# The count of keys: factor rows are stored before the waits for high parts and pointers

## What was changed

In the sync engine's program of `count_keys`, the loop that stores fetched factor rows, with its end, moves ahead of the wait for the rows of high parts and their two stores.

```diff
             for table in (t["by_dst"], t["by_src"]):
                 sp.dma_start(table[EPAD:SROWS, 0:REC], a["sentinel"]).then_inc(cleared, 16)
+            pipelined(sp, [(fe.store(sp), 0)], fe.count, 4)
+            fe.end(sp)
             sp.wait_ge(kept, 1)
             for k, table in enumerate((t["hi_src"], t["hi_dst"])):
                 sp.dma_start(table.rearrange("o (h c p) -> c (o h) p", h=2, p=P), hirow[0:HALF, k]).then_inc(cleared, 16)
-            pipelined(sp, [(fe.store(sp), 0)], fe.count, 4)
-            fe.end(sp)
             sp.wait_ge(pointed, 6)
             sp.dma_start(t["ptr"].rearrange("(h p l) o -> p h (l o)", h=2, p=P), jump[:, :, :]).then_inc(cleared, 16)
```

## The program it belongs to

```python
edge_index = jnp.stack([src, dst])
h = jnp.maximum(_layernorm(x, axis=-1), 0.0)
x = x + _L0_gnn_ref(h, edge_index, ...)
...
# third layer: receivers = dst
x_i = variables[senders]
x_j = factors[receivers]
x = jnp.concatenate([x_i, x_j], axis=-1)
msg = jax.nn.relu(x @ Wm + bm)
agg = jax.ops.segment_sum(msg, senders, num_segments=variables.shape[0])
```

## Baseline

| what | value |
|---|---|
| median of three runs | 4424.22 us (4423.14 to 4429.6) |
| the profiled execution: time, span | 4407.59 us, 4405.8 us |
| busy share of the span: PE, DVE, ACT, POOL | 68%, 73%, 51%, 67% |
| 30 to 160 us: busy PE, DVE, ACT, POOL | 89.73, 114.00, 126.59, 0.00 us |
| 212 to 291 us: busy PE, DVE, ACT, POOL | 0.00, 0.00, 0.00, 59.63 us |

### Profiler output for the unedited kernel

The page is one execution under the profiler, slowest core; times in us unless marked ns, Lnnn a source line. Parts: engine busy times, 40 slices in busy tenths (PEclk is TensorE's granted clock), DMA queues, the critical chain, the costliest instruction groups (busy, mean ns, idle before and its releaser), DMA issues. The chain is left out here.

```text
span 4405.8 us, 84033 instructions
## 1 busy us (share of the span) xinstructions
PE 2997.1 (68%) x17474; PEld 2329.5 (53%) x17474; DVE 3214.4 (73%) x12307; ACT 2240.0 (51%) x5694; POOL 2943.8 (67%) x2650
## 2 busy tenths in 40 slices
PE   5318886455454559977777769999999677553432
PEld 4217775222222237756555558888888455332321
DVE  7619996777777748876777758888887699765554
ACT  7417775111111116658777746666666444354443
POOL 0354444777777757756777767777777566477777
PEclk9759998555555559989999989999999899855555
DMA  3149998333333328873333234444443799732221
GB/s 29 52 121 312 308 307 252 90 86 93 89 97 91 98 77 283 282 227 75 85 90 91 70 119 154 152 153 153 152 154 130 210 282 288 195 70 67 67 65 57
DMA packets 780735, 635.93 MB, mean 144 GB/s; under 512 B 309152, under 2 KB 589983, under 8 KB 780628
## 3 DMA queue, kind: packets, MB, share of 16 engines
q1 hardware_dynamic: 705364, 499.14, 39.0%
q0 software_dynamic: 75264, 135.68, 11.1%
HBM read 356.51 MB, written 288.47 MB: 146 GB/s over the span
## 5 line engine op out<-in xcount | busy, mean ns | idle before, releaser
L1365 POOL DMA_INDIRECT F_got<-t_att,F_index x392 | 457.3, 1167 | 141.7 <-issue 118.3
L686 POOL DMA_INDIRECT t_by_dst<-A_prec,A_place x196 | 198.2, 1011 | 254.4 <-DVE A_prec L655 222.4
L1209 PE MATMUL C_psO<-k_w,C_r 128*128 128x128 f32 x3136 | 366.2, 275 | 0.0
L1209 PEld LDWEIGHTS C_psO<-k_w,C_r 128*128 128x128 f32 x3136 | 358.1, 192 | 0.0
L1392 POOL DMA_INDIRECT G_got<-t_x,G_index x196 | 239.8, 1224 | 133.8 <-DVE G_index L1275 86.7
L1365 POOL DMA_INDIRECT J_got<-t_x,J_index x196 | 221.7, 1131 | 105.8 <-issue 56.7
L673 POOL DMA_INDIRECT C_prec<-t_ptr,C_pindex x196 | 230.1, 1174 | 81.5 <-issue 53.5
L1374 POOL DMA_INDIRECT t_sum_dst<-F_rows,F_goal x196 | 226.7, 1157 | 66.2 <-issue 57.1
L1365 POOL DMA_INDIRECT F_got<-t_x,F_index x196 | 206.8, 1055 | 92.7 <-issue 49.4
L1408 PE MATMUL J_psK<-k_ident,J_rec 128*128 128x128 f32 x196 | 51.7, 417 | 296.2 <-ACT J_kr L1431 278.5
L2037 PE MATMUL F_psV<-k_ident,F_v 128*8 128x128 f32 x196 | 49.6, 407 | 293.9 <-DVE F_m L1959 254.2
(11 more groups left out here) (330 smaller groups left out, 10914.6 us busy)
## 6 DMA issues: line engine op xcount, KB each, us to landing
t_att<-A_o SPq DMA_DIRECT2D x98, 288.0 KB
t_x<-B_xo SPq DMA_DIRECT2D x98, 260.0 KB, 3.2
C_x<-t_x SPq DMA_DIRECT2D x98, 260.0 KB, 2.6
t_x<-C_xo SPq DMA_DIRECT2D x98, 260.0 KB
t_x<-C_xp SPq DMA_DIRECT2D x98, 260.0 KB, 2.1
G_xd<-t_x SPq DMA_DIRECT2D x98, 260.0 KB, 4.7
A_x<-in_x SPq DMA_DIRECT2D x98, 256.0 KB
t_gat<-A_o SPq DMA_DIRECT2D x98, 256.0 KB
```

The costliest lines, as they stand in the source:

```text
L686: self.nc.gpsimd.indirect_dma_start(self.table, bass.IndirectOffsetOnAxis(ap=self.place[:, m, j:j + 1], axis=0), self.rec[:, m, j, :], Non ...
L1209: last = nc.tensor.matmul(psO[:, j * P:(j + 1) * P], r[:, b, k, j * P:(j + 1) * P], w["w2"][:, k, :], start=(k == 0), stop=(k == 3))
L1365: nc.gpsimd.indirect_dma_start(self.got[k][:, m, j, :], None, x, bass.IndirectOffsetOnAxis(ap=self.index[:, m, k, j:j + 1], axis=0), bound ...
```

## On the chip

Faster: a run takes 2.3% less time than it did.

The changed kernel takes 4326.26 us (median of four, 4322.09 to 4327.62) against 4426.91 us for the kernel before beside it (4423.14 to 4431.54). The ratio is 0.9768, 95% interval 0.9757 to 0.978: 100.65 us less, 2.3%. A second comparison of the two, among the experiments, gave 0.9754 (0.9737 to 0.977).

A forecast was written before the change was run, and what follows sets the result against it. Fetching, behind an unneeded wait, was taken to bound the count of keys. VectorE's end at 194.8 us plus 7.3 us puts the next load at 202.1 instead of 303.46 us: 4424.2 - 101.4 = 4323 us, between 4316 and 4336.

The forecast's parts named there:

- The fetches stood idle behind a wait that they did not need: Count of keys: GpSimd, after four fetches, stood 138.8 us waiting for stores; next stage's load comes 101.4 us earlier.
- The store loop keeps its pace: Count of keys, sync queue: store loop starts at about 32.2 us and, at the old pace, ends at 162.2 us.
- VectorE becomes what ends the stage: Count of keys: with the new order the stage ends with VectorE at 194.8 us.
- Fetching and counting side by side stretch each other little: Count of keys: fetches beside dense counting stretch little; a VectorE slowed by some per cent costs up to 7 us.
- The rival: Count of keys: fetches and one-hot operations take nearly twice their time, stage past 303 us, kernel about 4435 us; chance 0.01.
- The passage from the stage's last work to the next load: End of count of keys: 7.3 us before and after the change, so the next load comes at 202.1 us.
- The sum for the kernel: Whole kernel: 4424.2 - 101.4 = 4323 us, with no work added and later stages only shifting.

## Looking back

### Why the prediction was right

**The fetches stood idle behind a wait that they did not need: right, and the main cause.** The prediction said that GpSimd, with four buffers, stood 138.8 us because the sync queue waited for the rows of high parts before its first factor store. (138.8 us is the sum of three waits for stores; the one behind the fourth fetch is 137.06 us. What the prediction called the last constant load, at 31.56 us, is a store of sentinel rows; the sum doesn't hang on it.) With the stores moved ahead, that idle time is 7.6 us, the next stage's first load moves from 303.5 to 199.2 us (104.3 us), and the kernel from 4426.9 to 4326.3 us (100.65 us). The cause was isolated from the queue's order: with the old order kept and 98 buffers, so that no fetch waits for a store, the kernel was 86.9 us faster than the kernel before beside it. With half of the stores moved ahead of the wait it was 69.7 us faster and the next stage began at 238.7 us, between 303.5 and 199.2 us.

**The store loop keeps its pace: nearly right.** It was taken as 130.0 us again and measured 131.9 us. The prediction gave it some 32 us of slack, up to VectorE's end at 194.8 us. That is too much: behind a late last fetch the next stage began 14.7 us after that fetch's start (below), and the last fetch starts at 161.74 us here, so an estimate from these numbers is that the loop could have slipped by about 23 us (199.2 - 14.7 - 161.7) before the next stage came later.

**VectorE becomes what ends the stage: right.** It was put at 194.8 us and ended at 195.0 us, and at 194.9 us in a second profile. With all fetches taken out and a plain copy in their place it ended at 194.8 us and the next stage began at 198.9 us, 0.24 us earlier than in the changed kernel. So only VectorE's chain is left there.

**Fetching and counting side by side stretch each other little: right in what it costs, a little off in size.** Fetches grew from a mean of 1020 to 1054 ns, one-hot operations from 283 and 281 to 300 and 303 ns, 6 to 8%. Without fetches the latter were 281 and 280 ns. The prediction allowed up to 7 us for this, and nothing of it can be told from the variation of VectorE's end (194.8 and 195.3 us in two profiles of the kernel before, 195.0 and 194.9 us in two of the changed one). The rival, that fetches and one-hot operations both take nearly twice their time and the kernel about 4435 us, falls with that. ScalarE was busy 126.6 of the 130 us between 30 and 160 us in both kernels and TensorE waited for its rows most (39.8 us before, 40.7 us after). VectorE's busy time in that stretch rose by 2.2 us only (114.0 to 116.2 us), less than its longer records add up to, because the records of neighbouring operations overlap; and its wait for TensorE shrank by 2.4 us (17.5 to 15.1 us). The Trainium skill's page "SBUF — State Buffer" (section "Who interferes with whom") says that VectorE in its two-port modes and GpSimd exclude each other for whole instructions, and that GpSimd can be starved of the time to generate descriptors. The trace agrees that the two disturb each other, but no starving is seen: the price is 34 ns for each fetch and about 20 ns for each one-hot operation. Whether these operations run in a two-port mode no run here shows.

**The passage from the stage's last work to the next load: the term of the sum that was mis-sized.** The prediction took 7.3 us for it in both kernels, after an assumed landing of the pointer store at 296.2 us. In the changed kernel it is 199.18 - 195.04 = 4.1 us, and 4.1 us without fetches as well. The last fetch of the kernel before, and that of the kernel with half of the stores early:

```profile
288.71 1.01 POOL L707 DMA_INDIRECT H_prows<-in_factors,k_ints  x1 [0.30 <-DMA H_prows<-in_factors,k_ints]
...
223.93 1.01 POOL L711 DMA_INDIRECT H_prows<-in_factors,k_ints  x1 [0.30 <-DMA H_prows<-in_factors,k_ints]
```

From the start of the last fetch to the next stage's first load the three profiles whose last fetch came late show 14.75 and 14.74 us (the kernel before, twice) and 14.73 us (half of the stores moved ahead), while from the pointer store it was 9.65, 9.87 and 10.54 us. With 98 buffers, where the last fetch was long done, it was 6.1 us from the pointer store. So the old stage most likely did not end with the pointer store but with GpSimd; this is read from the constant distance, the trace names no releaser, and which part of GpSimd's leaving takes that time was not tried. The next stage began at 199.2 us where 202.1 us was predicted, and the stage gained 104.3 us and not 101.4 us.

**The sum for the kernel: right, and closer than the sum deserves.** 4323 us was predicted and 4326.3 us measured. Of these 3.3 us, 2.7 are the kernel before, whose median moved from 4424.2 to 4426.9 us with a fourth time. The saving, 101.4 us predicted and 100.65 us measured, agrees to within 1 us by luck: the stage gave 3 us more than predicted, and the rest of the kernel took it back in that comparison. In a second comparison the saving was 108.1 us. Profiles of one kernel differ by several us in the stages that the change does not touch, so the 4 us by which the two savings lie below and above the stage's 104.3 us are no effect that these runs can resolve. It is also why the first two profiled spans, 4405.8 and 4323.9 us, differ by 81.9 us only: outside the changed stage the profile of the changed kernel was 22.4 us longer. Of that, 13.2 us lie in the factor stage, a late stage whose code is the same in both (444.8 against 431.6 us), which took 436.7 us in the next profile of the same code.

### What to carry to other kernels

A queue that executes its waits in order turns a wait for a late result into a wait for everything behind it. So look in the profile for a producer that fills its few buffers and then stands idle until an unrelated time (here 137 us, released by the first store after a wait for VectorE), and put what frees its buffers ahead of the late wait. The gain is the distance to what ends the stage next, here VectorE's chain and its passage at 199.2 us, and can be read before the change is made. Afterwards the idle time of the producer (here 7.6 us) shows whether it still waits.

### What the runs showed of the hardware beyond that

- A stage whose last work is an indirect fetch by GpSimd passes on late: 14.73 to 14.75 us from the start of that fetch (1.01 us long) to the next stage's first load in three runs, against 4.1 us from the end of VectorE's last operation. With the last fetch long done and the queue busy until the pointer store at 211.18 us, the next load came 6.1 us after that store was issued.
- Fetches of rows by GpSimd beside dense one-hot operations of VectorE in bf16 cost both sides a few per cent (1020 to 1054 ns, 283 to 300 ns); a plain copy of the same number of rows from DRAM to DRAM cost the one-hot operations nothing (281 ns).
- The stretch is not spread evenly. Of the one-hot operations that the timeline shows singly, 59 of 388 lasted 0.35 us or more in the changed kernel, 3 of 389 in the kernel before and none with the plain copy. Of these 59, 58 start 0.51 to 0.81 us after the start of a fetch, so a fetch stretches an operation at one point of its own run and leaves most of the others alone. Two fetches and the two slow operations beside them, from the changed kernel:

```profile
157.66 1.05 POOL L707 DMA_INDIRECT H_prows<-in_factors,k_ints  x1 [0.30 <-issue]
159.01 1.05 POOL L707 DMA_INDIRECT H_prows<-in_factors,k_ints  x1 [0.30 <-issue]
...
158.30 0.43 DVE L453 TENSOR_SCALAR H_hi<-k_iotab,k_key 128x256 bf16<-128x256 bf16 x1 [0.28 <-PE H_psC L459]
158.50 0.29 DVE L453 TENSOR_SCALAR H_lo<-k_iotab,k_key 128x256 bf16<-128x256 bf16 x1
...
159.69 0.40 DVE L453 TENSOR_SCALAR H_lo<-k_iotab,k_key 128x256 bf16<-128x256 bf16 x1
```
